# Second cross attention: earlier context and key loads, pieces in another order, the turn ahead of the round's second piece

### Which function is being tuned?

```python
q = (jnp.einsum('bld,ed->ble', x, Wq) + bq).reshape(b, l, h, dh)
kv = (jnp.einsum('bmc,ec->bme', y, Wkv) + bkv).reshape(b, m, h, 2 * dh)
k, v = (kv[..., :dh], kv[..., dh:])
att = jax.nn.softmax(jnp.einsum('blhd,bmhd->blmh', q, k) * scale, axis=2)
out = jnp.einsum('blmh,bmhd->blhd', att, v).reshape(b, l, d)
return jnp.einsum('bld,ed->ble', out, Wo) + bo
```

### Which lines change?

The context of batch 1 is loaded in the stage before, in two parts with semaphores of their own, and a context part is loaded again as soon as its splits are done; GpSimd subtracts in thirds (6 instructions a batch) and not in halves (4). Four key pieces go ahead of the query projection, whose result stays in PSUM; four of batch 0's value pieces go into rounds 0 and 1; batch 1's pieces take values first, then keys, packed into rounds 1 to 7. Stacking of keys and queries is reordered and the next stage's weights are loaded later. The folding of eight tiles' rows is done in two halves, into the banks of the pieces. A small exponential ahead loads ScalarE's table. In each round the first product with the values comes ahead of the turned scores in every round, and the turn comes ahead of the second piece.

```diff
             def _(sp):
-                load_context(sp, d, early, 0)
+                for b in range(2):
+                    for part in range(2):
+                        load_context(sp, d, early, b, part)
...
-NSPLIT = 4
+NSPLIT = 6
+THIRD = 534
...
+def load_context(sp, d, c, b, part):
+
+    if b > 0:
+        sp.wait_ge(c.split, 1 + (b - 1) * NSPLIT + 3 * (part + 1))
+        sp.wait_ge(c.cast, 1 + (b - 1) * 4 + 2 * (part + 1))
+    if part == 0:
+        sp.dma_start(c.stA[:, :], d["ctxT"][bass.ds(b, 1), 0:P].rearrange("o p c -> (o p) c")).then_inc(c.a_in, 16)
+    else:
+        for s in (0, 64):
+            sp.dma_start(c.stB[s:s + 64, :], d["ctxT"][bass.ds(b, 1), P:DC].rearrange("o p c -> (o p) c")).then_inc(c.b_in, 16)
...
+    part, third = n // 3, n % 3
+    hi, lo, src = ((o.ah, o.al, c.stA), (o.bh, o.bl, c.stB))[part]
+    s = slice(THIRD * third, min(THIRD * third + THIRD, M))
+    pool.wait_ge(c.cast, 1 + b * 4 + part * 2 + min(third + 1, 2))
...
-        pF = pUF[:, 128:128 + KC * NQ].rearrange("p (n i) -> p n i", n=KC)
+        pF = [pK[:, 1 - n, BANK - NQ:BANK] for n in range(KC)]
...
+        def work(b, i):
+
+            return PIECES[(i + NKP) % NP if b == 1 else i]
...
-        def beside(t, half):
-
-            i = 2 * (t % PAIRS) + half
-            return i if t < T2 and i < NP else None
+        def beside(b, t, half):
+
+            h, p = b + t // PAIRS, t % PAIRS
+            if h == 0 and p < 2:
+                return (([(0, 12), (0, 13)], []), ([(0, 14), (0, 15)], [(1, 0)]))[p][half]
+            if h == 0:
+                n = 2 * p - 3 + half + min(max(p - 4 + half, 0), 3)
+                return [(1, n), (1, n + 1)] if half == 0 and 4 <= p <= 6 else [(1, n)]
+            return [(h + 1, 2 * p + half)] if h < B - 1 and t < T2 else []
...
+                stack_keys(0, True, False, range(0, 3))
                 sp.wait_ge(qcl_done, 2 * KC)
-                for j in range(4):
-                    stack_queries(j)
-                    stack_keys(0, True, False, range(j, j + 1))
-                next_context(2)
-                stack_keys(0, True, False, range(4, PAIRS))
-                load_weights(m, d, sp, "a1")
+                stack_queries(0)
+                stack_keys(0, True, False, range(3, 4))
+                stack_queries(1)
+                stack_keys(0, True, False, range(4, 6))
+                stack_queries(2)
+                load_context(sp, d, c0, 2, 0)
+                stack_keys(0, True, False, range(6, PAIRS))
+                stack_queries(3)
+                load_context(sp, d, c0, 2, 1)
...
+                        s = t % PAIRS - (2 if b + par == 0 else 1)
+                        if not last and 0 <= s < NSPLIT:
+                            low_context(pool, c0, b + par + 2, hl[par], s)
...
+                    if i in (6, 15) and b > 0:
+                        pe.wait_ge(f_done, 1 + (b - 1) * KC + (i == 15))
...
-                    def fold_rows(par):
-
-                        pe.wait_ge(u_done, 1 + k0 + (par + 1) * PAIRS)
-                        for n in range(KC):
-                            for a in range(2):
-                                mm = pe.matmul(pF[:, n, :], u[:, par % 2, a, 4 * n:4 * n + 4, :].rearrange("p a c -> p (a c)"), fold,
-                                               start=(a == 0), stop=(a == 1))
+                    def fold_rows(par, n):
+
+                        pe.wait_ge(u_done, 1 + k0 + par * PAIRS + 4 * (n + 1))
+                        if b + par + n < B - 1:
+                            pe.wait_ge(kv_lo, 1 + (b + par + n + 1) * NP + (3 if n else 12))
+                        for a in range(2):
+                            mm = pe.matmul(pF[n], u[:, par % 2, a, 4 * n:4 * n + 4, :].rearrange("p a c -> p (a c)"), fold,
+                                           start=(a == 0), stop=(a == 1))
                         mm.then_inc(f_mm, 1)
...
-                        if least <= t - 3 and (t - 3) % PAIRS == PAIRS - 1:
-                            fold_rows((t - 3) // PAIRS)
                         valued = least <= t - 2 < T2
-                        first_pair = (t - 2) % PAIRS == 0
-                        if valued and not first_pair:
+                        if valued:
                             values(t - 2, 0)
                         if before:
                             turned_scores(t - 1, 0)
+                        if least <= t - 3 and (t - 3) % PAIRS == PAIRS - 1:
+                            fold_rows((t - 3) // PAIRS, 1)
                         beside_piece(t, 0)
-                        if valued and first_pair:
-                            values(t - 2, 0)
                         if now:
                             for j in (2, 3):
                                 scores(t, j)
@@ -1568,19 +1594,28 @@
                             turned_scores(t - 1, 1)
                         if valued:
                             values(t - 2, 1)
-                        beside_piece(t, 1)
                         if now:
                             turn_maximum(t)
-
+                        if t % PAIRS == 6 and t < T2:
+                            fold_rows(t // PAIRS, 0)
+                        beside_piece(t, 1)
...
+                for i in range(4):
+                    piece(0, 0, i, RING[i], 4)
                 for n in range(KC):
                     for c in range(KC):
                         mm = pe.matmul(pE[:, n, :], m.late["x1_wq"][:, c, P * n:P * n + P], m.xnT[:, c, :], start=(c == 0),
                                        stop=(c == KC - 1))
                     mm.then_inc(q_mm, 1)
-                for i in range(NP):
+                for i in range(4, NKP):
                     piece(0, 0, i, RING[i % 5], 4)
-                pe.wait_ge(kv_lo, 1 + NP)
-                pe.wait_ge(q_done, KC)
+                pe.wait_ge(kv_lo, 1 + NKP - 1)
+                for i in range(NKP, NKP + 2):
+                    piece(0, 0, i, pK[:, i % 2, :], 4)
+                pe.wait_ge(kv_lo, 1 + NKP)
+                pe.wait_ge(qcl_done, 2 * KC)
+                for i in range(NKP + 2, NKP + 4):
+                    piece(0, 0, i, pE[:, i % 2, :], 4)
...
+                        casts = (2, 3, 4, 5) if b + t // PAIRS == 0 else (0, 1, 3, 4)
+                        if not last and t % PAIRS in casts:
+                            n = casts.index(t % PAIRS)
+                            next_high(t // PAIRS, n // 2, n % 2)
...
+                act.activation(warm[:, :], parity[:, 0:1], ACT.Exp)
...
-                    act.activation(qT[:, n, :], pE[:, n, :], ACT.Identity, bias=m.late["x1_bq"][:, n:n + 1]).then_inc(q_done, 1)
-                for n in range(KC):
+                    act.activation(pE[:, n, :], pE[:, n, :], ACT.Identity, bias=m.late["x1_bq"][:, n:n + 1]).then_inc(q_done, 1)
                     act.wait_ge(q_done, n + 1)
                     for e in range(2):
-                        act.activation(qch[:, n, :, e, :], by_batch(qT[:, n, :]), ACT.Copy,
+                        act.activation(qch[:, n, :, e, :], by_batch(pE[:, n, :]), ACT.Copy,
```

More of the change, by code:

```diff
@@ L1244, in __init__ @@
         self.hl = [Parts(sb, "x1_ctx0", False)]
-        self.ctx_in, self.begun, self.cast, self.split, self.wparts = (
-            sem("x1_" + n) for n in ("ctx_in", "begun", "cast", "split", "wparts"))
+        self.a_in, self.b_in, self.begun, self.cast, self.split, self.wparts = (
+            sem("x1_" + n) for n in ("a_in", "b_in", "begun", "cast", "split", "wparts"))
     def prepare(self, pool, m):
@@ L1262, in prepare, with context_arrived @@
         split_context(pool, self, 0, self.hl[0])
[L1265 to L1275, removed]
+def load_context(sp, d, c, b, part):
[7 more added lines that the diff above has]
+            sp.dma_start(c.stB[s:s + 64, :], d["ctxT"][bass.ds(b, 1), P:DC].rearrange("o p c -> (o p) c")).then_inc(c.b_in, 16)
+def context_arrived(eng, c, b, part):
+    if part == 0:
+        eng.wait_ge(c.a_in, (b + 1) * 16)
+    else:
+        eng.wait_ge(c.b_in, (b + 1) * 32)
     eng.sem_inc(c.begun, 1)
-    return hi[:, 0:M], src[:, :]
 def low_context(pool, c, b, o, n):
-    hi, lo, src = ((o.ah, o.al, c.stA), (o.bh, o.bl, c.stB))[n // 2]
-    s = slice(0, HALF) if n % 2 == 0 else slice(HALF, M)
-    pool.wait_ge(c.cast, 1 + b * 2 + n // 2 + 1)
+    part, third = n // 3, n % 3
+    hi, lo, src = ((o.ah, o.al, c.stA), (o.bh, o.bl, c.stB))[part]
+    s = slice(THIRD * third, min(THIRD * third + THIRD, M))
+    pool.wait_ge(c.cast, 1 + b * 4 + part * 2 + min(third + 1, 2))
     pool.tensor_tensor(lo[:, s], src[:, s], hi[:, s], ALU.subtract).then_inc(c.split, 1)
 def split_context(pool, c, b, o):
-    for part in range(2):
-        pool.tensor_copy(*high_context(pool, c, b, o, part)).then_inc(c.cast, 1)
+    for part, (hi, src) in enumerate(((o.ah, c.stA), (o.bh, c.stB))):
+        context_arrived(pool, c, b, part)
+        pool.tensor_copy(hi[:, 0:M], src[:, :]).then_inc(c.cast, 2)
```

(117 more changed lines are left out.)

### What did one profiled run look like?

One profiled execution on the slowest core, in us unless ns is written; L12 is line 12 of the kernel. 1 busy time (PEld: TensorE's weight loads), 2 busy tenths in 40 slices (PEclk: granted clock), 3 DMA queues, 4 the chain that ended last, 5 costly groups with the idle time before them and its releaser, 6 DMA issues. The chain is left out here.

```text
span 1061.5 us, 24969 instructions
## 1 busy us (share of the span) xinstructions
PE 977.0 (92%) x10077; PEld 689.8 (65%) x10077; DVE 644.7 (61%) x1408; ACT 583.4 (55%) x917; POOL 648.5 (61%) x368
## 2 busy tenths in 40 slices
PE   6779999999999999999998887899999999998987
PEld 2247777777777777777557554566666666776564
DVE  4635555555555555553576666677777787865676
ACT  4545555555555555553452525666776776642656
POOL 4247777777778686873131834679878878774000
PEclk9899999999999999999998999999999999999999
DMA  9169999989999999683500219644354352302000
GB/s 322 62 118 178 174 177 172 178 174 172 175 174 184 178 168 170 128 127 57 174 2 2 63 34 213 172 126 116 81 130 122 71 133 56 86 3 85 1 2 20
DMA packets 243841, 126.87 MB, mean 120 GB/s; under 512 B 223200, under 2 KB 224752, under 8 KB 242544
## 3 DMA queue, kind: packets, MB, share of 16 engines
q1 hardware_dynamic: 243728, 125.29, 56.2%
HBM read 48.94 MB, written 0.52 MB: 47 GB/s over the span
## 5 line engine op out<-in xcount | busy, mean ns | idle before, releaser
L433 POOL TENSOR_TENSOR pl<-prob,ph 128x1604 bf16<-128x1604 f32 x64 | 206.7, 3229 | 117.4 <-ACT ph L631 117.4
L1420 POOL TENSOR_TENSOR x_low<-x_prob 128x1024 bf16<-128x1024 f32 (+1 forms) x128 | 198.9, 1575 | 69.9 <-ACT x_prob L1620 66.4
L624 ACT ACTIVATE prob<-pS,nmax 128x1604 f32<-128x1604 f32 x64 | 102.3, 1598 | 200.7 <-DVE nmax L690 200.7
L526 PE MATMUL pU<-ctx_nh,pth 128*128 128x192 bf16 (+1 forms) x832 | 204.8, 246 | 0.0
L526 PE MATMUL pU<-ctx_nh,ptl 128*128 128x192 bf16 (+1 forms) x832 | 204.6, 246 | 0.0
L526 PE MATMUL pU<-ctx_nl,pth 128*128 128x192 bf16 (+1 forms) x832 | 204.5, 246 | 0.0
L498 PE MATMUL pS<-ctx_ah,quA 128*128 128x400 bf16 (+1 forms) x512 | 152.1, 338 | 9.5 <-ACT prob L624 6.1
L664 DVE TENSOR_REDUCE mx<-pS 128x1 f32<-128x802 f32 x128 | 127.2, 994 | 24.7 <-PE pS L506 13.4
L674 DVE TENSOR_SCALAR u<-pU,rinv 128x192 f32<-128x192 f32 x64 | 26.7, 418 | 145.8 <-PE pV L534 140.5
L631 ACT ACTIVATE ph<-prob 128x1604 bf16<-128x1604 f32 x64 | 98.6, 1540 | 5.9
L498 PEld LDWEIGHTS pS<-ctx_ah,quA 128*128 128x128 bf16 x512 | 50.3, 98 | 61.0 <-issue 23.2
(11 more groups left out here) (437 smaller groups left out, 2318.2 us busy)
## 6 DMA issues: line engine op xcount, KB each, us to landing
x_ks<-x_kh SPq DMA_DIRECT2D x128, 100.1 KB, 2.2
stN<-in_ctxn SPq DMA_DIRECT2D x24, 288.0 KB, 3.6
x_ks<-x_kl SPq DMA_DIRECT2D x64, 100.1 KB, 2.2
x_stA<-in_ctxT SPq DMA_DIRECT2D x8, 800.5 KB, 5.7
x_stB<-in_ctxT SPq DMA_DIRECT2D x16, 400.2 KB, 7.5
stA<-in_ctxT SPq DMA_DIRECT2D x8, 400.5 KB, 4.2
stA<-in_ctxT SPq DMA_DIRECT2D x8, 400.0 KB, 4.1
stN<-in_ctxn SPq DMA_DIRECT2D x8, 384.0 KB, 4.0
```

The lines of the kernel that those rows point to most:

```text
L433: pool.tensor_tensor(pl[:, k, 0:M0], prob[:, k, :], ph[:, k, 0:M0], ALU.subtract).then_inc(lo_done, 1)
L526: mm = pe.matmul(pU[:, 0:DC], pr[0:w, k, n, :], cx[0:w, n, :], start=(n == 0 and a == 0), stop=(n == MC - 1 and a == 2))
L624: act.activation(prob[:, k, :].rearrange("p (n c) -> p n c", n=4), banks[:, :, 0:KW], ACT.Exp, bias=nmax[:, k:k + 1], scale=SCALE, accum_o ...
L1420: pool.tensor_tensor(low[:, k, chunks, :], prob[:, k, chunks, :], high_bits(k, chunks), ALU.subtract).then_inc(low_done, 1)
```

### How long did it take before?

| what | before |
|---|---|
| median of 3 runs, us | 1062.57 (1062.05 to 1064.39) |
| the profiled execution, us | 1063.65 |
| its span, us | 1061.5 |
| TensorE matmul busy | 977.0 (92%) |
| VectorE busy | 644.7 (61%) |
| ScalarE busy | 583.4 (55%) |
| GpSimd busy | 648.5 (61%) |
| granted TensorE clock, mean | 0.985 |

### What happened to the run time?

Run time went up by 3.6%.

The changed kernel takes 1101.61 us (median of 4 runs, 1101.01 to 1103.94) against 1063.48 us for the kernel before: a ratio of 1.0358, 95% interval 1.0336 to 1.0380. It is 38 us slower.

What follows compares the result with a forecast made beforehand. The prediction took each round of the second cross attention's loop as a serial chain of TensorE, VectorE, TensorE, with TensorE busiest. Its sum was 1062.6 - 5 - 2 + 13, about 1068.5 us; predicted 1068, range 1056 to 1077.

Steps and rivals of the forecast that it cites:

- lighter folding and splits: Second cross attention's loop: folding in halves and six short splits, 1.71 us each becoming near 1.14, give some 2 us more.
- The mechanism of the turn: Steady rounds: TensorE waits for VectorE's maximum, the piece behind that wait delays the next scores; plus 0.21 us a round, 13 us.
- TensorE's work is near 3.9 a round: Steady rounds: TensorE's own work in us, the base to which the uncovered wait for the maximum was added.
- less the 0.55 hidden, plus 1.5, it comes to 4.85: Steady round: 3.9 us of work less 0.55 hidden, plus 1.5 from scores to maximum, gives 4.85 against 4.64.
- starts with batch 1's values, not keys: Loop start: part of the reordering expected to bring round 3 about 8 us earlier, where ScalarE idled 6.80 and 4.06 for keys.
- The start: Loop start: round 0 near 650 us and round 3 about 8 us earlier, less 3 for packed pieces: minus 5.
- packed pieces: Rounds 0 to 7: pieces now packed there take back 3 us of the 8 gained by round 3.
- The strongest way to the other side: Waits on other engines set the round, the moved turn costs nothing, the start gives 9 us: 1053 us; faster 0.30.

### Why was the prediction right in its direction and wrong in its size?

The prediction was 1068 us (1056 to 1077), slower with a chance of 0.58. It was the sum of three terms on a kernel of 1062.6: 5 us less for an earlier start, 2 less for lighter folding and splits, 13 more for the turn. The kernel took 1101.6 us.

The main cause of the outcome is the place of the turn: the product by which TensorE transposes the negated maximum, and for which it waits on VectorE. The change put it ahead of the piece, the round's share of the next batch's keys or values. With the turn put back behind the second piece, and nothing else, the changed kernel took 1065.2 us in place of 1101.6; with the turn moved ahead, and nothing else, the kernel before took 1097.2 us in place of 1064.7. Point by point:

- **The mechanism of the turn: right.** It was said that TensorE must wait for VectorE's negated maximum with only 0.55 us of work ahead, that the piece then stands between the turn and the next scores, and that the earlier activation of the turned maximum buys nothing. The changed kernel shows TensorE's weight loads standing 35.1 us over 40 rounds ahead of the turn (11.2 before) and VectorE 25.5 us for the next scores. The Trainium skill, page "TensorE: Matmul & The Clock Gate", section "The mechanism", states that matmuls keep program order in start and end; by that rule, no piece could slip ahead of the waiting turn, and the trace agrees: the piece's first matmul starts at 807.17, 0.05 us behind the turn at 807.12.
- **Its size: the term "TensorE's work is near 3.9 a round" was too small, and this is the step that failed.** From it came "less the 0.55 hidden, plus 1.5, it comes to 4.85". The wait in this sum was not too small: 0.95 us net was forecast. (The last scores end at 800.63 by their row, not at 800.47; that shortens the 0.55 and the 1.5 alike and leaves their difference.) The work was. TensorE's busy time over the 40 steady rounds, before and after, is the first figure behind the length of the stretch:

```profile
736.60:923.70 187.10, 172.69 (x2336) 126.03 (x2337) 147.84 (x321) 133.69 (x227) 150.77 (x98) 1.00 0.42 103
751.20:957.40 206.20, 170.71 (x2331) 131.72 (x2328) 150.03 (x320) 134.54 (x226) 152.19 (x105) 1.00 0.37 89
```

  After the change that is 4.27 us a round (an upper bound of the work, as the ends of products are modelled), and it was 4.32 before. The idle rest of the 206.2 us is 35.5: 31.0 ahead of the turn, 0.78 a round, and 4.2 of the other 4.5 in the first rounds of the five batches. So the round is 4.27 + 0.78 + 0.11, 5.16 us, where 3.9 + 0.95 had been forecast. The forecast 4.85 holds for four rounds of eight: 4.86, 4.86, 4.81 and 4.84 us, one piece of the usual size behind the turn. It leaves out what the others do besides. One has a value piece of twice the size behind the turn and takes 5.35. Two carry half a folding each (some 0.45 us of products) and take 5.32 and 5.30. In the first of a batch TensorE also waits 0.85 us for the low part of the previous batch's last value piece, because that piece is now made behind the turn, and the round takes 5.87. The mean is 5.16 against 4.68 before: 19.1 us over 40 rounds. The last seven rounds add 4.6. In them no piece is left, and filler products that keep TensorE busy stand between the turn and the next scores, 0.76 us of them (975.43 to 976.19): even work that makes nothing becomes part of the chain there.
- **Its size as such was taken net of a gain.** What the rest of the change gives to the steady rounds was put at 2 us; which part of it gives more was not tried. With the turn put back, 40 of them take 178.5 us against 187.1 before, 8.6 less. With the turn ahead in both, they take 206.2 and 208.5: the serial chain leaves 2.3 of the 8.6. So the turn costs 0.69 us a round in the changed kernel (206.2 - 178.5 = 27.7 over 40) where 0.21 had been forecast against the kernel before, and 36 us in all where the sum had 13 net.
- **A stall of the DMA queue was missed.** The step "starts with batch 1's values, not keys" counted the wait it takes away from ScalarE and not the one it makes. The keys of batch 1 come last, their stacking waits 26.8 us in the queue, and the load of batch 3's context stands behind five pairs of them. One round took 16.1 us for 5.1. Of this, TensorE stood 8.5 us and then had half its clock until the round's end. The term stood at nothing in the sum. With that load issued ahead of the keys the round took 6.1, and the kernel 1094.9 us.
- **The start: right for three rounds, then wrong.** Round 3 was forecast 8 us earlier and came 6.1 earlier (its first reduction at 668.8 against 674.9). TensorE's granted clock, a mean of 0.83 from 660 to 680 us before and 1.00 after, may have a part in that; no run separates it. Less 3 for packed pieces, 5 should have been left at round 8; it was 0.8 late instead. Rounds 4 to 6, which carry three pieces each, took 6.8, 6.7 and 7.4 us against 4.4, 4.4 and 4.6 before, 7.4 us more and not 3. With the turn back and the context load early they still take 6.8, 6.7 and 7.5: TensorE waits up to 1.8 us there for the low part of the piece that last used the bank. That this, the two banks, is all of it was not tried.
- **The strongest way to the other side** was put at 1053 us, for a turn that costs nothing. It counted 9 us for the start, where the terms of the sum give 5 + 2. With the turn last and the context load early the kernel took 1056.0 us, 0.9922 of the kernel before: the rest of the change is worth 8.7 us. That this is near the 7 of the sum is luck in part: 5 were forecast for the start and 2 for the steady rounds, and it is the steady rounds that give 8.6.

The sum as measured, from the starts of the reductions: -1.4 for the start, +2.3 for rounds 0 to 8, +13.7 for 8 to 16 (11 of it the round with the stalled load), +19.1 for 16 to 56, +4.6 for the last seven: 38.3 us, against 38.1 between the medians.

### What carries over to other kernels?

In a loop where engine A waits for B's reduction and B for A's next product, the filler work of A belongs inside B's latency, ahead of the instruction that waits for B; moved behind that instruction it becomes part of the ring, even where it is no new work (0.69 us a round here, 36 us in all). When the order in which data is made changes, read the program of the DMA queue again: a load that was free to go can stand behind transfers that are now ready last. And take an engine's work per round from the mean of many rounds, or give rounds that carry extra work (folds, a third piece) their own line: one light round was read as 3.9 us of work, the busy time of 40 has a mean of 4.27.

### What was not expected of the hardware?

Nothing in single durations at the full clock: matmuls, reductions and casts took the same time within about 1% before and after. The clock itself was not expected to move. Behind the 8.5 us in which TensorE stood it was granted 0.50 (1.2 of 2.4 GHz) from 706 to 715 us, and with the context load early once more from 694 to 697, without such a wait; both times two products of the scores took 1.06 us for 0.60. Also unexpected was how little a full engine tells: TensorE was busy (by ends that are modelled) 172.7 of 187.1 us (92%) in the steady rounds before and 170.7 of 206.2 (83%) after, and with the turn back and the load early 169.6 of 178.5 (95%), so that 92% still had 8.6 us of room over 40 rounds.
